# Second layer's attention: K and V of two head groups projected together, 384 columns at a time

### Which function is being tuned?

```python
x = x + _L1_xattn_ref(_layernorm(x), ctx, Wq, Wk, Wv, Wo)

def _L1_xattn_ref(latents, context, Wq, Wk, Wv, Wo):
    hidden = concatenate([context, latents], axis=1)
    q = (latents @ Wq.T).reshape(b, q_len, 16, 96)
    k = (hidden @ Wk.T).reshape(b, s_len, 4, 96)
    v = (hidden @ Wv.T).reshape(b, s_len, 4, 96)
    ...
    scores = einsum('bkgqd,bksd->bkgqs', q, k) / sqrt(96)
    out = einsum('bkgqs,bksd->bkgqd', softmax(scores), v)
    ...
    return out @ Wo.T
```

### What was edited?

In L1 the even step of a pair of head groups now projects K and V of both groups at once (`pair_kv`), one batch entry at a time: 384 columns in place of 192. They go into rings of tiles that the odd group's steps read later, so that the odd group's eight steps project queries alone. Even steps put the second batch entry's projection after the transposes of Q and K. VectorE empties the first entry's bank ahead of the sums of the softmax, and the second one after the copy of the transposed K. In steps that prepare an odd step ScalarE copies the queries out of PSUM, and TensorE makes two of the output projection's three chunks ahead of the transposes of the probabilities and the third behind them. In the first pair of groups the residual's update of these steps moves ahead, to the next turn of VectorE's loop. Weights of L1 get a layout and slots of their own.

```diff
+        self.paired = self.packed
+    def q_cols(self, g):
+        if not self.paired:
+            return self.cols
+        return HG * self.d if g % 2 else HG * self.d + 4 * self.d
...
-    L1 = Attention(4, 96, 2, None, False, 1, START, 4)
-    L2 = Attention(8, 128, 1, 1e-5, True, 0, L1.end, L1.c0 + CHUNKS * 4 + 4)
-    L3 = Attention(8, 128, 2, 1e-6, False, 1, L2.end, L2.c0 + CHUNKS * 8 + 4)
+    L1 = Attention(4, 96, 2, None, False, (3, 4), START, 4)
+    L2 = Attention(8, 128, 1, 1e-5, True, (0, 1), L1.end, L1.c0 + CHUNKS * 4 + 4)
+    L3 = Attention(8, 128, 2, 1e-6, False, (1, 0), L2.end, L2.c0 + CHUNKS * 8 + 4)
...
+        K_RING, V_RING = 2, 3
+        WQh[4], o = at("l1_odd_q_hi", [P, KD, HG * dp], F32R, w_at)
+        WQl[4], o = at("l1_odd_q_lo", [P, KD, HG * dp], F32R, o)
...
+        Vsh, o = at("v_pair_hi", [P, T + V_RING, 2 * dp], F32R, o)
+        Vsl, o = at("v_pair_lo", [P, T + V_RING, 2 * dp], F32R, o)
...
+        q_hat[0], o = at("q_hat0", [P, HG * dp], F32, work)
+        q_hat[1], o = at("q_hat1", [P, HG * dp], F32, o)
...
+        Ks, o = at("k_pair", [P, T + K_RING, 2 * dp], F32, v_at)
...
+        def pair_slots(t, ring):
+            return slice(t, T + t % ring + 1, T + t % ring - t)
+        def pair_slot(s, ring):
+            return T + s % T % ring if s < T else s - T
+        def kv_event(s):
+            return 2 * (s % T)
...
+                    queries(n, t, slot)
+                def queries(n, t, slot):
                     pe.wait_ge(sem("hat"), n)
                     passes(ps["q"][:, 0:HG * d],
                            [(tile_of(HTh, k, t, 1), tile_of(HTl, k, t, 1),
                              WQh[slot][:, k, 0:HG * d], WQl[slot][:, k, 0:HG * d])
                             for k in range(KD)]).then_inc(sem("q_mm"), 1)
+                def pair_kv(m, t, j, slot):
+                    pe.wait_ge(sem("v_lo"), l.n0 + m)
+                    pe.wait_ge(sem("hat_k"), l.n0 + m)
+                    st_ = lambda H, k: H[:, k, 2 * t + j, :, :].rearrange("p j s -> p (j s)")
+                    passes(ps["kv"][:, 0:4 * d],
+                           [(st_(HTh, k), st_(HTl, k), WQh[slot][:, k, HG * d:(HG + 4) * d],
+                             WQl[slot][:, k, HG * d:(HG + 4) * d]) for k in range(KD)]).then_inc(sem("kv_mm"), 1)
+                def transpose_qk_pair(n, m, s):
+                    pe.wait_ge(sem("hat"), n + 1)
+                    pe.wait_ge(sem("hat_k"), l.n0 + m + 2)
+                    pe.wait_ge(sem("qT_ev"), n)
+                    pe.wait_ge(sem("kT_ev"), n)
+                    for h in range(HG):
+                        pe.transpose(ps["qT"][0:d, h * P:(h + 1) * P], q_hat[n % 2][:, h * d:(h + 1) * d], ident[:, :])
+                    for j in range(2):
+                        last = pe.transpose(ps["kT"][0:d, j * P:(j + 1) * P],
+                                            Ks[:, pair_slot(s, K_RING), j * d:(j + 1) * d], ident[:, :])
+                    last.then_inc(sem("qkT_mm"), 1)
+                def values_pair(n, m, s):
+                    pe.wait_ge(sem("pT_lo"), n + 1)
+                    pe.wait_ge(sem("v_lo"), l.n0 + m + 2)
+                    pe.wait_ge(sem("oT_lo"), n)
+                    v = pair_slot(s, V_RING)
+                    for b in range(NB):
+                        c = slice(b * 2 * P, (b + 1) * 2 * P)
+                        last = passes(ps["oT"][0:d, c], [(Vsh[:, v, b * d:(b + 1) * d], Vsl[:, v, b * d:(b + 1) * d],
+                                                          pTh[:, c], pTl[:, c])])
+                    last.then_inc(sem("av_mm"), 1)
...
+                def project_out_pair(n, t, slot, g, first, end):
+                    if t == 0 and first == 0:
+                        pe.wait_ge(sem("w_lo"), g * CHUNKS + (l.c0 + CHUNKS))
+                    if first == 0:
+                        pe.wait_ge(sem("oT_lo"), n + 1)
+                        pe.wait_ge(sem("x_add"), n)
+                    for h in range(first, end):
+                        oh, ol = oTh[:, h * P:(h + 1) * P], oTl[:, h * P:(h + 1) * P]
+                        pe.matmul(ps["y"][:, :], oh, WOh[slot][:, h, :], start=(h == 0), stop=False)
+                        pe.matmul(ps["y"][:, :], oh, WOl[slot][:, h, :], start=False, stop=False)
+                        last = pe.matmul(ps["y"][:, :], ol, WOh[slot][:, h, :], start=False, stop=(h == l.o_chunks - 1))
+                    if end == l.o_chunks:
+                        last.then_inc(sem("y_mm"), 1)
...
+                if l.paired:
+                    pe.wait_ge(sem("w_lo"), l.c0 + KD)
+                    pe.wait_ge(sem("ln_lo"), (phase - 1) * T + 1)
+                    pair_kv(0, 0, 0, slots[0])
+                    queries(n0, 0, slots[0])
+                    norm_T(phase, 4)
+                    norm_T(phase, 5)
+                    pair_kv(1, 0, 1, slots[0])
+                    norm_T(phase, 6)
+                    norm_T(phase, 7)
+                    transpose_qk_pair(n0, 0, 0)
+                    pe.wait_ge(sem("ln_lo"), (phase - 1) * T + 2)
+                    pair_kv(2, 1, 0, slots[0])
+                    queries(n0 + 1, 1, slots[0])
+                    pe.wait_ge(sem("ln_lo"), phase * T)
+                    scores(n0)
+                    pair_kv(3, 1, 1, slots[0])
+                else:
+                    project(n0, 0, slots[0], 0)
+                    for t in range(4, T):
+                        norm_T(phase, t)
+                    transpose_qk(n0)
+                    project(n0 + 1, 1, slots[0], 0)
+                    pe.wait_ge(sem("ln_lo"), phase * T)
+                    scores(n0)
...
+                        def pair_step():
+                            u = (s + 2) % (2 * T)
+                            p = i + (s + 2) // (2 * T)
+                            g = 2 * p + u // T
+                            if u % T == 0:
+                                pe.wait_ge(sem("w_lo"), g * CHUNKS + (l.c0 + KD))
+                            m = p * 2 * T + kv_event(u)
+                            if u < T:
+                                pair_kv(m, u, 0, slots[0])
+                            queries(n + 2, u % T, slots[u // T])
+                            v = (s + 1) % (2 * T)
+                            transpose_qk_pair(n + 1, (i + (s + 1) // (2 * T)) * 2 * T + kv_event(v), v)
+                            if u < T:
+                                pair_kv(m + 1, u, 1, slots[0])
+                                transpose_p(n)
+                            early = 0 if u < T else 2
+                            if n > n0:
+                                o_of = (n - 1, (s - 1) % T, slots[(s - 1) // T % 2], 2 * i + (s - 1) // T)
+                                project_out_pair(*o_of, 0, early or 3)
+                            if u >= T:
+                                transpose_p(n)
+                                if n > n0:
+                                    project_out_pair(*o_of, 2, 3)
+                            scores(n + 1)
+                            values_pair(n, i * 2 * T + kv_event(s), s)
...
+                def q_pair(n):
+                    act.wait_ge(sem("q_mm"), n + 1)
+                    act.wait_ge(sem("qkT_mm"), n - 1)
+                    copy(q_hat[n % 2][:, :], ps["q"][:, 0:HG * d]).then_inc(sem("hat"), 1)
+                def v_pair(n, m, t, j):
+                    act.wait_ge(sem("kv_mm"), l.n0 + m + 1)
+                    act.wait_ge(sem("av_mm"), n - 2)
+                    copy(Vsh[:, pair_slots(t, V_RING), j * d:(j + 1) * d],
+                         ps["kv"][:, 0:4 * d].rearrange("p (g c) -> p g c", g=2)[:, :, d:2 * d]).then_inc(sem("v_hi"), 1)
...
+                        u, p = (s + 2) % (2 * T), i + (s + 2) // (2 * T)
+                        kv_too = l.paired and u < T and p <= last_i
+                        if l.paired:
+                            if kv_too:
+                                v_pair(n + 2, p * 2 * T + kv_event(u), u, 0)
+                            elif u >= T:
+                                q_pair(n + 2)
+                            if s == 2 * T - 2 and i > last_i - 1:
+                                norm_hi(phase + 1, 0)
+                                norm_hi(phase + 1, 1)
...
+                        if kv_too:
+                            v_pair(n + 2, p * 2 * T + kv_event(u) + 1, u, 1)
                         pT_out(n)
...
+                def kv_pair(n, m, t, j):
+                    kv = ps["kv"][:, 0:4 * d].rearrange("p (g c) -> p g c", g=2)
+                    cols = slice(j * d, (j + 1) * d)
+                    dve.wait_ge(sem("v_hi"), l.n0 + m + 1)
+                    slot = pair_slots(t, V_RING)
+                    sub(Vsl[:, slot, cols], kv[:, :, d:2 * d], Vsh[:, slot, cols].bitcast(F32)).then_inc(sem("v_lo"), 1)
+                    dve.wait_ge(sem("qkT_mm"), n - 1)
```

(154 more changed lines are left out.)

### What did one profiled run look like?

How to read it: one execution, slowest core, us unless ns; L and a number is a source line. 1 busy time by engine, 2 the same in 40 slices (tenths; PEclk the granted TensorE clock), 3 DMA queues, 4 the chain that set the end, 5 groups by cost and what they waited for, 6 DMA issues and landing times.

```text
span 2026.2 us, 31371 instructions
## 1 busy us (share of the span) xinstructions
PE 1961.4 (97%) x11702; PEld 1654.8 (82%) x11702; DVE 1440.7 (71%) x2824; ACT 780.2 (39%) x1583; POOL 591.9 (29%) x389
## 2 busy tenths in 40 slices
PE   8797899999989999999999998999999999999999
PEld 2133799999868888888888886899999999998987
DVE  7998577777866676776666767566666767676785
ACT  2241533433453444444344333333333333333333
POOL 5895411110032232222222214222221313122212
PEclk9999999999999999999999999999999999999999
DMA  5102100100021011011011001010100101010001
GB/s 145 42 0 47 52 28 19 34 28 3 2 73 38 24 45 38 24 45 37 25 45 37 27 5 62 16 45 16 37 27 27 38 24 42 20 37 27 27 1 42
DMA packets 29765, 68.50 MB, mean 34 GB/s; under 512 B 6192, under 2 KB 7344, under 8 KB 29616
## 3 DMA queue, kind: packets, MB, share of 16 engines
q1 hardware_dynamic: 29232, 65.97, 10.6%
q10 hardware_dynamic: 384, 0.52, 0.1%
HBM read 60.13 MB, written 2.10 MB: 31 GB/s over the span
## 4 chain that ended last, share of the span: by engine, by line
PE 84%; DVE 6%; POOL 4%; issue 3%; ACT 1%; DMA 0%; DVEq 0%; POOLq 0%; ACTq 0%
PE ps_y L370 7%; PE ps_y L372 7%; PE ps_y L371 7%; PE ps_q L370 7%; PE ps_q L372 7%; PE ps_q L371 7%; PE ps_s L643 6%; PE ps_kv L372 6%; PE ps_kv L371 6%; PE ps_kv L370 6%; PE ps_qT L628 3%; POOL pv_prod L1199 3%; PE ps_oT L370 2%; PE ps_oT L372 2%; PE ps_oT L371 2%
## 5 line engine op out<-in xcount | busy, mean ns | idle before, releaser
L1141 POOL TENSOR_TENSOR rnorm<-meansq,mhalf 128x5 f32<-128x5 f32 (+1 forms) x128 | 159.2, 1244 | 959.1 <-DVE meansq L1548 959.1
L1544 DVE TENSOR_REDUCE sumsq<-squares 128x5 f32<-128x640 f32 (+1 forms) x128 | 113.5, 887 | 286.7 <-ACT squares L940 286.7
L370 PE MATMUL ps_kv<-wqkv_hi,hT_hi 128*128 128x256 f32 (+1 forms) x1024 | 287.1, 280 | 1.5 <-DVE qk_hat L1563 1.5
L774 ACT ACTIVATE oT_hi<-ps_oT 128x512 fp32r<-128x512 f32 (+2 forms) x256 | 117.9, 461 | 442.5 <-PE ps_oT L372 441.3
L372 PE MATMUL ps_kv<-wqkv_hi,hT_lo 128*128 128x256 f32 (+1 forms) x1024 | 287.3, 281 | 0.0
L371 PE MATMUL ps_kv<-wqkv_lo,hT_hi 128*128 128x256 f32 (+1 forms) x1024 | 286.9, 280 | 0.0
L370 PE MATMUL ps_y<-wo_hi,oT_hi 128*128 128x512 f32 x608 | 253.4, 417 | 3.3 <-DVE oT_lo L1267 3.2
L370 PE MATMUL ps_q<-wqkv_hi,hT_hi 128*128 128x512 f32 (+1 forms) x640 | 246.9, 386 | 0.0
L372 PE MATMUL ps_q<-wqkv_hi,hT_lo 128*128 128x512 f32 (+1 forms) x640 | 245.7, 384 | 0.0
L371 PE MATMUL ps_q<-wqkv_lo,hT_hi 128*128 128x512 f32 (+1 forms) x640 | 245.5, 384 | 0.0
L372 PE MATMUL ps_y<-wo_hi,oT_lo 128*128 128x512 f32 x608 | 240.6, 396 | 0.0
(11 more groups left out here) (317 smaller groups left out, 4147.3 us busy)
## 6 DMA issues: line engine op xcount, KB each, us to landing
stage<-in_l_qkv SPq DMA_DIRECT2D x64, 384.0 KB, 3.0
stage<-in_l_o SPq DMA_DIRECT2D x36, 512.0 KB, 3.7
stage<-in_l_qkv SPq DMA_DIRECT2D x16, 288.0 KB, 2.8
v_by_head<-v_padded SPq DMA_DIRECT2D x32, 66.0 KB, 2.3
ctxn<-in_ctx SPq DMA_DIRECT2D x8, 256.0 KB, 5.2
x<-in_x SPq DMA_DIRECT2D x4, 512.0 KB, 7.4
ctxT<-in_ctxT SPq DMA_DIRECT2D x1, 2048.0 KB, 7.9
out_x<-x SPq DMA_DIRECT2D x8, 256.0 KB, 2.0
```

What stands on the lines that cost most here:

```text
L370: pe.matmul(out, sh, mh, start=(k == 0), stop=False)
L774: return act.activation(out, in_, ACT.Copy)
L1141: pool.tensor_tensor(rs[:, 0:k], ms[:, 0:k], mhalf[:, 0:k], ALU.pow).then_inc(sem("rnorm"), 1)
L1544: dve.tensor_reduce(ss[:, 0:nq], sq[:, 0:nq * d].rearrange("p (h c) -> p h c", h=nq), AX.X, ALU.add)\
```

### How long did it take before?

| | |
|---|---|
| time, median of 3 (range) | 2029.01 us (2028.16 to 2031.01) |
| profiled execution: time, span | 2028.04 us, 2026.2 us |
| TensorE (PE) busy, share of span | 1961.4 us, 97% |
| VectorE (DVE) busy | 1440.7 us, 71% |
| ScalarE (ACT) busy | 780.2 us, 39% |
| GpSimd (POOL) busy | 591.9 us, 29% |
| share of TensorE in the chain that ended last | 84% |
| TensorE busy in the 160 us from 340 to 500 us (inside L1) | 160.0 us |
| VectorE busy in the same stretch | 120.8 us |
| granted TensorE clock in that stretch | 1.00 of full speed |

### Did it help?

The edit hardly moved the run time (-0.31%).

The kernel with the change takes 2023.45 us (median of 10 runs, 2022.22 to 2025.46) where the kernel before takes 2029.57 us beside it. The ratio is 0.9969, with a 95% interval of 0.9960 to 0.9977: 0.3% faster, about 6 us. One of the ten executions of the kernel before took 6271 us; the median of the other nine is 2029.10 us, which makes the gain 5.65 us. The profiled execution took 2023.25 us, with a span of 2021.4 us.

What follows compares the result with a forecast made beforehand. The prediction took TensorE to bound the kernel in L1, with the softmax the limit in short steps. Its terms, -18 + 8 + 2 + 1.5, made about -6.5 us: 2022 us, between 2015 and 2030 us.

Steps and rivals of the forecast that it cites:

- The saving on TensorE: L1's K and V projections: wide passes at 0.174 to 0.178 us save 1.1 us for each of 16 pairs, 18 us in all.
- The short step: L1 steps without K and V: 6.92 us of TensorE, softmax the limit at 7.4 us; 16 give back about 8 us.
- The last eight steps: Last eight short steps of L1: VectorE's residual update and statistics add some 0.25 us each, 2 us given back.
- The prologue: Start of L1: needs the emptied K and V bank four times in quick succession, losing another 1 to 2 us.
- the loop through the probabilities: L1 step without K and V: scores, probabilities after 5.45 us, transposes, third output chunk, next scores; 7.4 us.

### Why was the prediction right, and which of its steps were not?

**The main cause.** The change replaces two projections of 192 columns by one of 384 in 16 pairs of steps. A pass of 384 columns costs 0.174 us and one of 192 costs 0.111 us, so a pair of steps needs 11.07 + 6.92 us of TensorE and not 2 x 9.58 = 19.16 us: 16 x 1.17 = 18.7 us less. More than half of that is given back, because TensorE now outruns VectorE in the short steps, which project queries alone: they take 7.50 to 8.00 us in place of 6.92 (a step of before, 9.58 us, less the 2.66 us of its K and V), 11.2 us more in 16 steps. With VectorE relieved of three small subtractions there, a short step took 6.94 us (up to 7.31 in the second pair) and the kernel 2011.8 us; the kernel with the change takes 2023.5 us and the one before 2029.6 us.

**The saving on TensorE: right.** The prediction took 0.174 to 0.178 us for a wide pass from the rows of the queries' projection, and 18 us in all. "TensorE: Matmul & The Clock Gate" in the Trainium skill says under "Back-to-back issue gap" that in a stream of weight loads and matmuls both together set the spacing, with about 81 ns at 128 columns and 131 ns at 512. The traces agree that time grows more slowly than columns; the page's figures do not hold for this kernel's matmuls, which come 0.234 us apart at 512 columns, and the measured spacings decide.

**The short step: the right loop, sized too small.** The prediction had a loop of 7.4 us through the probabilities: they are ready 5.45 us after TensorE leaves the scores, and 1.94 us of transposes, third output chunk and scores lie behind them. The latency held exactly (353.32 - 347.87 us); what lies behind took 355.44 - 353.32 = 2.12 us. Together that is 7.57 us, so this loop gave back 10.3 us in 16 steps and not 8.

The prediction called the softmax the limit. The rows show that the softmax's sums stand behind the outputs' low parts in VectorE's queue: the exponentials are ready at 350.83 us, the low parts at 351.66 us, and the sums start at 351.69 us. The prediction also gave TensorE no other wait in the step. It has one, for the same low parts: TensorE gets to the output projection, moved ahead of the transposes, at about 351.33 us. By the rows this wait costs nothing as long as the probabilities come later, but it is the next limit. Shortening the softmax's sums by 0.53 us saved only 0.2 us a step, down to 7.37 us, where this wait holds it. Leaving out 0.9 us of the low parts, which come first on VectorE and delay both releases, saved 0.63 us. No run hastened the low parts for the projection alone.

**The last eight steps: a term that was mis-sized.** The residual's update and the statistics were to cost 0.25 us more a step. They cost 0.15 us in three steps, 0.4 us in one and nothing in four, about 0.9 us together and not 2.

**The prologue: wrong sign.** It was to lose 1 to 2 us to the K and V bank. TensorE does wait 1.17 us for that bank once, at 253.19 us. But the kernel before had idled there as well, 1.10 and 0.59 us ahead of two transposes of the normalised tiles, and the longer projections now fill these gaps:

```profile
242.93 0.63 PE L389 MATMUL ps_s<-ident,xn 128*128 128x128 f32 x4 [1.10 <-DVE hT_lo L1267]
...
244.15 0.63 PE L389 MATMUL ps_pT<-ident,xn 128*128 128x128 f32 x4 [0.59 <-DVE hT_lo L1267]
```

From the last such transposes ahead of the first projection (235.53 us before, 235.04 after) to the third scores it takes 37.44 us, not 31.89. That is 5.55 us more, where the K and V of four steps cost 4 x 1.5 = 6 us more: 0.5 us won.

**What the prediction left out: the clock behind L1.** With the change TensorE spends some 10 us of the stretch from L1's last scores to L2's first at 1.2 GHz and not at 2.4 GHz; before it was some 4 us. The stretch takes 65.1 us in place of 61.9, and so 3.2 us of L1's gain are lost again between these two profiles. It was 64.8 to 65.4 us in the profiles of five variants that keep the waits in the short steps, wherever in time L1 ended, spare matmuls in the idle time of L1's last steps among them, and 61.9 us in the one variant without these waits, which leaves out the fourth head's low parts.

So the low clock went with the waits, but that they cause it is not shown. Each kernel has one profile, and the mean granted clock over the span differs between executions of one and the same kernel. With the change it was 0.991 or 0.992 in seven of ten executions (2023.25 to 2025.46 us) and 0.995 in three (2022.22 to 2022.36 us). In the kernel before it was 0.990 to 0.992 in 13 of 32 executions and 0.993 to 0.995 in 19. The profile of the changed kernel has 0.992, those of the kernel before and of the variant without these waits have 0.994 and 0.995. A mean does not tell where in the span the clock was low, so how often the stretch of either kernel takes 61.9 us stays open.

The same page of the Trainium skill says under "What's actually happening" that activity releases a clock that is half-rate by default. This trace does not show the activity of the short steps at work: TensorE's busy time in eight of them (324.28 to 384.78 us) was 59.35 of 60.50 us, against 80.00 of 80.00 us in the same part of the kernel before, but the granted clock was 1.00 in both. It fell only between 562 and 564 us, to 0.50 from 564 to 572 us, and TensorE had run without a wait since 559.24 us.

**The sum.** From L1's first projection to its last scores it came to 299.36 us after 307.02, 7.7 us less where the terms of the prediction make 6.5. They missed both ways: the saving was 0.7 us larger, the prologue and the last eight steps gave back 3 us less, and the loop through the probabilities gave back 2.3 us more. With 3.2 us lost behind L1, and other stretches that move by some tenths, the profiled spans differ by 4.8 us. That the forecast of 2022 us came so near the measured 2023.45 us is in part luck, as these misses and the clock that was left out nearly cancel.

**What the parts of the change are worth.** The wide passes pay only together with the order of the work. With the first bank emptied behind the softmax's sums the kernel took 2031.6 us, no better than before. With the transposes ahead of the whole output projection it took 2043.8 us, worse than before. The queries' copy on ScalarE is worth nothing: on VectorE the kernel took 2023.4 us.

### What carries over to other kernels?

Where one engine bounds every step alike, work moved between steps makes short steps, and in those another engine's chain becomes the limit: add up each chain anew for the shortest step, and compare every release with the moment at which the bounding engine now gets there. The last release sets the step, and the one before it how much is won by hastening the last. Where two waits lie behind one engine's queue, shorten the operation that comes first; it counts for both. Look at the clock of the next stage too: here short waits went with a lower one there, though it is not shown that they caused it.

### What did the runs show of the hardware that was not expected?

One and the same kernel does not get the same clock in every execution. With the change the mean granted clock was 0.991 or 0.992 in seven executions, which took 2024.42 us in the median, and 0.995 in three, which took 2022.35 us. TensorE's clock also fell to half in the middle of work: in the profile of the changed kernel it did so at about 562 us, though the engine had run without a wait since 559.24 us.

Three VectorE subtractions on 32 x 128 elements take 0.287 us each, more than half of the 0.55 us of one on 96 x 384, with nine times the elements and three times as many per partition: three of them cost the short steps more than the large one.
